# New slots for a tile's work in a 1024-step recurrence, with a shorter order of operations in two norms

## The chip, the cores and the metric

One core of one Trainium2 chip runs the kernel. The metric is the device time of one execution in microseconds, given as the median of several runs. The profile is of one execution, taken by the hardware profiler.

## The reference

Six layers act on x, 4 sequences of 1024 tokens with 128 features:

```
x = x + 0.5 * ffn(norm(x), w_up, w_down)        # "pre"
x = x + rnn(norm(x), Wi, bi, Wh, bh)            # the recurrence
x = x + 0.5 * ffn(norm(x), w_up, w_down)        # "post"
x = x + 0.5 * last_norm(norm(x))                # "norm 1"
x = x + trajectory(norm(x), guides)             # "traj"
x = x + 0.5 * last_norm(norm(x))                # "norm 2"

ffn:        ternary weights; y = gelu(rms_norm(x) @ up); rms_norm(y) @ down
rnn:        h[t] = tanh(Wi x[t] + bi + Wh h[t-1] + bh)
last_norm:  (y - mean) / sqrt(var + 1e-5) * ln_g + ln_b   (the inputs make the rest of its layer unused here)
trajectory: differences of neighbouring tokens, their length, unit vectors, dot products with 64 guides,
            softmax over the guides, a weighted sum over a window of 8 steps
```

## The kernel before

The tokens lie in 32 tiles of 128 rows: 32 time steps of 4 sequences each. The recurrence is the spine. Its step k works on 4 columns: PE adds the last product to ZP (line 879), ACT makes `guess` = tanh(ZP) (line 396), then `HF` and `h_near` from Z (lines 389, 390), DVE makes `h_lo` = HF − guess (line 476), and PE multiplies `h_near`, `guess` and `h_lo` by the parts of Wh for the next step. Each of these engines runs its queue in order.

All other work is written by hand into the gaps. While tile r is in the recurrence, iteration r holds four stages of other tiles: "pre" (norm and first ffn of tile r+1, and the input product), "first" (second ffn of tile r−1 and the first half of norm 1), "traj" (the rest of norm 1 and the trajectory of tile r−2, up to v_hi and v_lo) and "last" (window sum, norm 2 and store of tile r−3). `fill(r, par, k)` of an engine holds what it does in slot k. ACT and DVE run slot k behind their part of step k; PE runs slot k behind the products of step k+1; POOL and SP have no part in the recurrence and run the slots one after another. Whatever a slot waits for, the next step of the recurrence waits for too, on that engine.

Iterations −1 and 0 also prepare weights and guides (`first_tile`, `prepare_guides`). Behind the last step, `after_recurrence` lists the remaining stages (iteration 32: first, last, traj; 33: last, traj; 34: last) by a rank number for each stage and slot; every engine's queue takes them in this order, so it only says what stands ahead of what.

Names that matter: `n_u`, `n_ug`, `n_xb` (lines 500, 320 and 336, 366 and 329) are the two norms' (y − mean)·r, the same times half_g, and y + half_b; `n_r` is the root r that POOL makes (line 311); `diff` (line 642) is the difference of neighbouring normalised tokens, of which the earlier one comes by an SBUF to SBUF transfer (`emb_before`, line 223, "shift"); `sq_junk` (line 432) sums its squares; `mag`, `magc`, `irec`, `imag`, `c1`, `unit` (lines 652 to 666) make the unit vector; `dots`, `th`, `omt`, `rec`, `ex` are the softmax; `g_low` on POOL (line 305) subtracts the rounded part of the Gelu from the full one (`pre_g_parts`, `post_g_parts`), and `down` on PE needs it; `presd` is POOL's root for the pre block.

Of the kernel before, what the change touches and what calls it, by code (L numbers as in the profile page):

```python
# [39 lines left out]
SHIFT_SLOT = 8  # L40
TAIL_DELAY = 6


def build(nc, x, wup_t, wdown_t, wi_t, wh_t, b_i, b_h, guides, ln_g, ln_b, ident32, ident16, diag_mask,
          window_mats, window_eps, out):
    ctx = ExitStack()
    with ctx:
# [61 lines left out]
        for s in ("pre", "post"):  # L109
# [16 lines left out]
        N1 = dict(bn=sb("n1_bn", [P, 6]), mv=sb("n1_mv", [P, 3]), r=sb("n1_r", [P, 1]), u=sb("n1_u", [P, D]),  # L126
                  ug=sb("n1_ug", [P, D]), xb=sb("n1_xb", [P, D]))
        N2 = dict(bn=sb("n2_bn", [P, 6]), mv=sb("n2_mv", [P, 3]), r=sb("n2_r", [P, 1]), u=sb("n2_u", [P, D]),
                  ug=sb("n2_ug", [P, D]), xb=sb("n2_xb", [P, D]))
# [32 lines left out]
        for n in ("lnbn", "lnmv", "lnve", "lnr", "xn", "xnT", "xnhi", "xnlo", "hT", "x2",  # L162
                  "n1bn", "n1mv", "n1ve", "n1r", "n1u", "n1ug", "n1xb", "x4", "ebn", "emv", "eve", "er", "emb",
# [3 lines left out]
                  "n2u", "n2ug", "n2xb", "x6",  # L167
# [26 lines left out]
        def after_recurrence():  # L194


            placed = [(k, TILES, "first", k) for k in range(STEPS)]
            for k in range(STEPS):
                late = TAIL_DELAY if k > SHIFT_SLOT else 0
                placed.append((k, TILES, "last", k))  # L200
                placed.append((k + late, TILES, "traj", k))
                placed.append((STEPS - 1 + TAIL_DELAY + k, TILES + 1, "last", k))
                placed.append((STEPS - 1 + late + k, TILES + 1, "traj", k))
                placed.append((2 * STEPS - 1 + TAIL_DELAY + k, TILES + 2, "last", k))
            rank = {(TILES, "first"): 0, (TILES, "last"): 1, (TILES, "traj"): 2, (TILES + 1, "last"): 3,
                    (TILES + 1, "traj"): 4, (TILES + 2, "last"): 5}
            return [(r, stage, k) for _, r, stage, k in sorted(placed, key=lambda e: (e[0], rank[e[1], e[2]]))]

# [6 lines left out]
        def _(sp):  # L215
            def moves(r, par, k, only=None):
# [4 lines left out]
                if k == 7 and traj:  # L221
# [4 lines left out]
                if k == 13 and traj and r - 1 < TILES:  # L226
                    after(sp, "diff", n_b)
                    sp.dma_start(emb_before[0:BATCH, :], emb[par][P - BATCH:P, :]).then_inc(S["shift"], 16)
                if k == 14 and last:
# [6 lines left out]
            sp.dma_start(w32[:, 0, :], wup_t).then_inc(S["in_up"], 16)  # L236
            sp.dma_start(w32[:, 1, :].rearrange("p (b d) -> p b d", b=BLOCKS),
                         wdown_t.rearrange("(b p) d -> p b d", p=P)).then_inc(S["in_down"], 16)
            sp.dma_start(id32[:], ident32).then_inc(S["in_id"], 16)
# [30 lines left out]
        def _(pool):  # L270
# [42 lines left out]
            def fill(r, par, k, only=None):  # L313
                pre, first, traj, last = stages(r, only)
                n_pre, n_a, n_b, n_c = r + 2, r, r - 1, r - 2
                if k == (23 if r < 0 else 12) and r + 2 < TILES:
                    root(F["pre"]["sd"][:], F["pre"]["mv"][:, 1:3], p_half[:], "preve", "presd", r + 3)
                if k == 0 and traj:
                    after(pool, "n1u", n_b)
                    nc.gpsimd.tensor_tensor(N1["ug"][:], N1["u"][:], half_g[:], ALU.mult).then_inc(S["n1ug"], 1)  # L320
# [4 lines left out]
                if k == 5 and traj:  # L325
                    root(e_r[:], e_mv[:, 2:3], p_mhalf[:], "eve", "er", n_b)
                if k == 6 and last:
                    after(pool, "x5", n_c)
                    nc.gpsimd.tensor_tensor(N2["xb"][:], x5[:], half_b[:], ALU.add).then_inc(S["n2xb"], 1)
                if k == 8 and last:  # L330
# [3 lines left out]
                if k == 10 and last:  # L334
                    after(pool, "n2u", n_c)
                    nc.gpsimd.tensor_tensor(N2["ug"][:], N2["u"][:], half_g[:], ALU.mult).then_inc(S["n2ug"], 1)
# [6 lines left out]
                if k == 16 and r == 0:  # L343
                    root(gsm[:, 2:3], gsm[:, 0:1], p_half[0:GUIDES, 0:1], "gprep", "gps", 2)
                if k == 17:
                    if traj:
                        after(pool, "unit", n_b)
                        nc.gpsimd.tensor_tensor(vn[:], unit[:], c1[:].to_broadcast([P, D]),
                                                ALU.mult).then_inc(S["vn"], 1)
# [4 lines left out]
                if k == 19 and first:  # L354
# [26 lines left out]
        def _(act):  # L381
# [31 lines left out]
            def fill(r, par, k, only=None):  # L413
                pre, first, traj, last = stages(r, only)
                n_pre, n_a, n_b, n_c = r + 2, r, r - 1, r - 2
                if k == 4 and pre:
# [11 lines left out]
                if k == 12 and first:  # L428
                    gelu_high("post", n_a, 0)
# [728 lines left out]
```

## Time and profile before

| | before |
|---|---|
| median of 3 runs | 691.46 us (691.36 to 691.57) |
| the profiled execution | 692.29 us, span 690.5 us, clock 1.000 |
| busy share of the span | PE 77%, PE weight loads 58%, DVE 77%, ACT 71%, POOL 48% |
| chain that ended last | PE 61%, ACT 29%, DVE 3%, POOL 1% |
| DMA | 9.08 MB, 13 GB/s in the mean, nearly all in the first 17 us |

The span runs from the first to the last instruction; the execution's time holds some more on both sides. The chain that ended last follows back from the last instruction to what released it at each step. In a timeline, a row gives the start, the duration, the engine, the line, the operation with its output and inputs, and in brackets how long the engine was idle before it and who released it.

### The profile page before, as it was taken

What the parts mean: (1) busy time and instruction counts of PE and PEld (TensorE: products, weight loads), DVE (VectorE), ACT (ScalarE), POOL (GpSimd) and SP (SyncE); (2) the same over time, 40 slices, a digit from 0 to 9 for tenths busy, and PEclk for the clock granted to TensorE, in tenths of its full rate; (3) what the DMA queues carried; (4) which work ended last, traced back from release to release, by engine and by line L of the source; (5) the groups of instructions that cost most, each with busy time, mean ns of one, the idle gap of its engine ahead of it and who ended that gap; (6) DMA issues with size and microseconds to landing.
All of it is one profiled execution on the core that took longest, in us unless ns stands there. A gap on an engine that the chain in (4) does not pass through costs nothing.

```text
span 690.5 us, 21893 instructions
## 1 busy us (share of the span) xinstructions
PE 529.9 (77%) x7139; PEld 403.6 (58%) x7139; DVE 534.9 (77%) x3176; ACT 486.9 (71%) x3650; POOL 329.6 (48%) x597
## 2 busy tenths in 40 slices
PE   3677788888888888888788888887888888887631
PEld 2455566666666666666666666666666666666410
DVE  6556888887888888888888878888888878887664
ACT  1577777777777777777777777777777777777611
POOL 3244454555544555554445455554545555444342
DMA  7000000000000000000000000000000000000000
GB/s 196 7 2 6 7 5 10 9 10 9 10 6 8 9 10 9 9 9 10 6 6 9 10 9 10 9 7 9 7 9 10 9 10 9 6 8 9 9 9 11
DMA packets 15592, 9.08 MB, mean 13 GB/s; under 512 B 1330, under 2 KB 15348, under 8 KB 15476
## 3 DMA queue, kind: packets, MB, share of 16 engines
q1 hardware_dynamic: 15476, 7.67, 4.0%
q8 instruction: 56, 0.92, 0.6%
q14 instruction: 60, 0.49, 0.2%
HBM read 3.48 MB, written 2.10 MB: 8 GB/s over the span
## 4 chain that ended last, share of the span: by engine, by line
PE 61%; ACT 29%; issue 5%; DVE 3%; POOL 1%; DMA 0%; SPq 0%; POOLq 0%; DVEq 0%
PE ZP L879 15%; PE U L875 14%; ACT guess L396 10%; PE Z L875 9%; PE DN L875 8%; ACT HF L389 6%; ACT h_near L390 6%; PE TA L875 5%; PE Z L879 3%; PE TA L948 3%; ACT pre_g_parts L405 2%; PE DN L948 2%; PE ZP L875 1%; ACT pre_a_hi L400 1%; ACT xn_hi L400 1%
## 5 line engine op out<-in xcount | busy, mean ns | idle before, releaser
L875 PEld LDWEIGHTS Z<-guess,wh_parts 128*128 128x128 bf16 x3069 | 161.4, 105 | 224.5 <-issue 184.1
L396 ACT ACTIVATE guess<-ZP 128x4 f16<-128x4 f32 x1024 | 178.3, 174 | 142.3 <-PE ZP L879 132.0
L879 PE MATMUL ZP<-h_near,wh_low 128*128 128x4 f16 x1023 | 168.0, 164 | 115.5 <-ACT h_near L390 111.5
L476 DVE TENSOR_TENSOR h_lo<-HF,guess 128x4 f16<-128x4 f32 x1024 | 164.9, 161 | 106.9 <-ACT HF L389 86.5
L875 PE MATMUL Z<-guess,wh_parts 128*128 128x4 f16 x3069 | 226.3, 167 | 0.0
L390 ACT ACTIVATE h_near<-Z 128x4 f16<-128x4 f32 x1024 | 176.2, 172 | 0.0
L879 PE MATMUL Z<-h_lo,wh_low 128*128 128x4 f16 x1023 | 167.9, 164 | 0.0
L389 ACT ACTIVATE HF<-Z 128x4 f32<-128x4 f32 x1024 | 163.4, 160 | 0.2
L902 PEld LDWEIGHTS <-wh_low 128*128 128x128 f16 x1023 | 141.3, 138 | 8.0
L914 PEld LDWEIGHTS <-wh_low 128*128 128x128 f16 x1023 | 106.5, 104 | 0.0
L311 POOL TENSOR_TENSOR n_r<-n_mv,p_mhalf 128x1 f32<-128x1 f32 x64 | 39.1, 611 | 84.5 <-DVE n_mv L495 84.5
L305 POOL TENSOR_TENSOR pre_g_parts<-pre_g,pre_g_parts 128x256 f16<-128x256 f32 x64 | 43.3, 677 | 22.0 <-ACT pre_g L410 22.0
L305 POOL TENSOR_TENSOR post_g_parts<-post_g,post_g_parts 128x256 f16<-128x256 f32 x64 | 42.8, 669 | 16.6 <-ACT post_g L410 16.5
L311 POOL TENSOR_TENSOR post_rms<-post_ss,p_half 128x1 f32<-128x1 f32 x32 | 17.5, 548 | 50.9 <-DVE post_junk L522 50.9
L875 PE MATMUL DN<-down_w,pre_g_parts 128*128 128x128 f16 x256 | 37.7, 302 | 1.6 <-POOL pre_g_parts L305 1.6
L875 PE MATMUL U<-down_w,post_g_parts 128*128 128x128 f16 x256 | 37.7, 303 | 1.2 <-POOL post_g_parts L305 1.1
L875 PE MATMUL U<-post_g_parts 128*128 128x256 f16 x128 | 37.6, 399 | 0.0
L875 PE MATMUL DN<-pre_g_parts 128*128 128x256 f16 x128 | 37.5, 397 | 0.0
L500 DVE TENSOR_SCALAR n_u<-x,n_mv,n_r 128x128 f32<-128x128 f32 x64 | 27.3, 426 | 10.3 <-POOL n_r L311 10.1
L692 DVE RECIPROCAL rec<-omt 128x64 f32<-128x64 f32 x64 | 34.7, 543 | 0.0
L311 POOL TENSOR_TENSOR ln_r<-ln_mv,p_mhalf 128x1 f32<-128x1 f32 x32 | 17.6, 549 | 35.7 <-DVE ln_mv L489 35.7
L875 PE MATMUL U<-pre_a_lo,up_w 128*128 128x128 f16 x128 | 33.6, 314 | 0.0
(195 smaller groups left out, 1373.8 us busy)
## 6 DMA issues: line engine op xcount, KB each, us to landing
result<-X SPq DMA_DIRECT2D x32, 64.0 KB, 1.6
emb_before<-emb SPq DMA_DIRECT2D x32, 62.0 KB
X<-x SPq DMA_DIRECT2D x3, 512.0 KB, 6.8
emb_before<-emb SPq DMA_DIRECT2D x32, 2.0 KB
X<-x SPq DMA_DIRECT2D x1, 448.0 KB, 4.1
w<-w_up_t SPq DMA_DIRECT2D x1, 256.0 KB, 2.8
w<-w_down_t SPq DMA_DIRECT2D x1, 256.0 KB, 3.2
wmats<-window_mats SPq DMA_DIRECT2D x1, 192.0 KB, 4.7
```

The costliest lines, as they stand in the source:

```text
L305: nc.gpsimd.tensor_tensor(f["g_parts"][:, b, 1, :], f["g"][:, half * 256:half * 256 + 256].rearrange("p (b c) -> p b c", b=2), f["g_parts" ...
L311: nc.gpsimd.tensor_tensor(dst, src, exponent, ALU.pow).then_inc(S[made], 1)
L389: nc.scalar.activation(HF[:, cols], Z[par][:, cols], ACT.Tanh).then_inc(h_ready, 1)
L390: nc.scalar.activation(h_near[par][:, cols], Z[par][:, cols], ACT.Tanh).then_inc(near_ready, 1)
L396: nc.scalar.activation(guess[par][:, cols], ZP[:, cols], ACT.Tanh).then_inc(guess_ready, 1)
L476: nc.vector.tensor_tensor(h_lo[par][:, cols], HF[:, cols], guess[par][:, cols], ALU.subtract).then_inc(hlo_ready, 1)
L692: nc.vector.reciprocal(rec[:, c], omt[:, c]).then_inc(S[f"rec{half}"], 1)
L875: return nc.tensor.matmul(dst, stationary, moving, start=start, stop=stop, skip_group_check=True)
L879: return nc.tensor.add_instruction(mybir.InstMatmult(name=nc.get_next_instruction_name(), start_tensor_calc=start, stop_tensor_calc=stop, ...
L902: nc.tensor.ldweights(wh_low[:])
L914: nc.tensor.ldweights(wh_low[:])
L948: nc.tensor.transpose(dst, src, id32[:]).then_inc(S[made], 1)
```

## The change

- The names `n1_u`, `n1_ug`, `n2_u`, `n2_ug` go. DVE makes t = (y − mean)·half_g in one operation as soon as the mean is there, ahead of the root, and then x4 (norm 1) or X (norm 2) = t·r + xb in one more. POOL's multiply by half_g goes. Norm 1's aggregate and eps stand around v in slot 30, t in slot 31, x4 in slot 0.
- Most of a tile's work moves by a slot: on PE the pre transpose 3 to 2, `up` 6 and 8 to 5 and 6, the unit transpose 17 to 16, the post `down` 18 and 21 to 17 and 20; on ACT the Square 13 to 12, the post Gelus 12, 17, 19 to 13, 16, 18, u_hi 18 to 17, th 21 to 20; on DVE a_lo 5 to 4, emb 6 to 5, norm 2 by one to four slots, diff 12 to 11, magc to unit by one slot, xn_lo 25 to 26; on POOL the same where it follows, presd 12 to 10, the second post subtraction 19 to 18.
- The input product and the dot products change the order of their terms, so that those with the low part come last.
- In the prologue the identity is the third transfer, ahead of w_down; the up weights' threshold and ternary form come ahead of the sum over the down weights.
- Behind the recurrence the ranks are new. Tile 30's trajectory is spread further, and tile 31's from `diff` on starts earlier. Its unit transpose goes to another PSUM bank (`unit_bank`).

The core of the diff:

```diff
+            def behind_first(k):
+                return k + (0 if k <= 10 else 6 if k <= 17 else 7 if k <= 19 else 8 if k <= 23 else 11 if k == 24 else 12)
...
-                placed.append((k + late, TILES, "traj", k))
-                placed.append((STEPS - 1 + TAIL_DELAY + k, TILES + 1, "last", k))
-                placed.append((STEPS - 1 + late + k, TILES + 1, "traj", k))
-                placed.append((2 * STEPS - 1 + TAIL_DELAY + k, TILES + 2, "last", k))
+                placed.append((behind_first(k), TILES, "traj", k))
+                placed.append((43 + k, TILES + 1, "last", k))
+                placed.append((k + (31 if k <= 10 else 29), TILES + 1, "traj", k))
+                placed.append((60 + k, TILES + 2, "last", k))
...
+            sp.dma_start(id32[:], ident32).then_inc(S["in_id"], 16)
             sp.dma_start(w32[:, 1, :].rearrange("p (b d) -> p b d", b=BLOCKS),
                          wdown_t.rearrange("(b p) d -> p b d", p=P)).then_inc(S["in_down"], 16)
-            sp.dma_start(id32[:], ident32).then_inc(S["in_id"], 16)
...
-                if k == (23 if r < 0 else 12) and r + 2 < TILES:
+                if k == (23 if r < 0 else 10) and r + 2 < TILES:
                     root(F["pre"]["sd"][:], F["pre"]["mv"][:, 1:3], p_half[:], "preve", "presd", r + 3)
-                if k == 0 and traj:
-                    after(pool, "n1u", n_b)
-                    nc.gpsimd.tensor_tensor(N1["ug"][:], N1["u"][:], half_g[:], ALU.mult).then_inc(S["n1ug"], 1)
...
-                if k == 12 and first:
-                    gelu_high("post", n_a, 0)
-                if k == 13 and traj:
+                if k == 12 and traj:
                     after(act, "diff", n_b)
                     nc.scalar.activation(sq_junk[:], diff[:], ACT.Square, accum_out=mag2[:]).then_inc(S["mag2"], 1)
+                if k == 13 and first:
+                    gelu_high("post", n_a, 0)
...
+            def gained(dst, src, mv, need, made, n):
+                after(dve, need, n)
+                nc.vector.scalar_tensor_tensor(dst, src, mv[:, 0:1], half_g[:], ALU.subtract,
+                                               ALU.mult).then_inc(S[made], 1)
...
                 if k == 0 and traj:
-                    normalise(N1["u"][:], x3[:], N1["mv"], N1["r"][:], "n1r", "n1u", n_b)
+                    after(dve, "n1t", n_b)
+                    after(dve, "n1r", n_b)
+                    nc.vector.scalar_tensor_tensor(x4[pb][:], N1["t"][:], N1["r"][:], N1["xb"][:], ALU.mult,
+                                                   ALU.add).then_inc(S["x4"], 1)
...
-                if k == 16 and traj:
+                if k == 15 and traj:
                     after(dve, "irec", n_b)
                     nc.vector.scalar_tensor_tensor(imag[:], mag[:], MAG_EPS, irec[:], ALU.is_gt,
                                                    ALU.mult).then_inc(S["imag"], 1)
...
-                if k == 6 and pre:
+                if k in (5, 6) and pre:
+                    if r == -1 and k == 5:
+                        pe.wait_ge(S["tern"], 1)
                     for i in range(4):
-                        up("pre", r + 2, i)
+                        up("pre", r + 2, 4 * (k - 5) + i)
```

## Rows read from the trace of the kernel before

**Rows 1.** The whole chain of waits in order of time: start, duration, what.
```profile
63.86 0.46 PE U L875 x4
...
619.38 0.46 PE U L875 x4
```
**Rows 2.** Timeline of ACT, steps 7 to 10 of one tile: start, duration, instruction.
```profile
301.84 0.18 ACT L396 ACTIVATE guess<-ZP 128x4 f16<-128x4 f32 x1 [0.25 <-PE ZP L879]
...
302.40 0.39 ACT L405 ACTIVATE pre_g_parts<-U 128x256 f16<-128x256 f32 x1 [0.21 <-PE U L875]
...
303.86 0.17 ACT L396 ACTIVATE guess<-ZP 128x4 f16<-128x4 f32 x1
```
**Rows 3.** Timeline of all engines, steps 13 to 16 of the same tile.
```profile
305.27 0.67 POOL L305 TENSOR_TENSOR pre_g_parts<-pre_g,pre_g_parts 128x256 f16<-128x256 f32 x1
...
305.46 0.62 DVE L642 TENSOR_TENSOR diff<-emb,emb_before 128x128 f32<-128x128 f32 x1
...
305.69 0.17 ACT L396 ACTIVATE guess<-ZP 128x4 f16<-128x4 f32 x1
...
306.08 0.28 DVE L645 TENSOR_TENSOR X<-n_ug,n_xb 128x128 f32<-128x128 f32 x1
...
306.12 0.31 ACT L432 ACTIVATE sq_junk<-diff 128x128 f32<-128x128 f32 x1
...
307.59 0.17 ACT L396 ACTIVATE guess<-ZP 128x4 f16<-128x4 f32 x1 [0.16 <-PE ZP L879]
```
**Rows 4.** Timeline of all engines, steps 1 to 3 of the same tile.
```profile
298.25 0.34 DVE L500 TENSOR_SCALAR n_u<-x,n_mv,n_r 128x128 f32<-128x128 f32 x1 [0.25 <-POOL n_r L311]
...
298.74 0.17 ACT L396 ACTIVATE guess<-ZP 128x4 f16<-128x4 f32 x1 [0.25 <-PE ZP L879]
...
299.41 0.17 ACT L396 ACTIVATE guess<-ZP 128x4 f16<-128x4 f32 x1 [0.25 <-PE ZP L879]
```
**Rows 5.** Timeline of all engines, `guess` of steps 21 and 27.
```profile
310.66 0.17 ACT L396 ACTIVATE guess<-ZP 128x4 f16<-128x4 f32 x1 [0.25 <-PE ZP L879]
...
314.30 0.17 ACT L396 ACTIVATE guess<-ZP 128x4 f16<-128x4 f32 x1 [0.25 <-PE ZP L879]
```
**Rows 6.** Timeline of all engines, slots 14 to 16.
```profile
307.12 0.66 POOL L305 TENSOR_TENSOR post_g_parts<-post_g,post_g_parts 128x256 f16<-128x256 f32 x1
...
307.37 0.14 DVE L652 TENSOR_SCALAR magc<-mag 128x1 f32<-128x1 f32 x1
...
307.98 0.16 DVE L660 SCALAR_TENSOR_TENSOR imag<-mag,irec 128x1 f32<-128x1 f32 x1
...
308.18 0.28 DVE L666 TENSOR_SCALAR unit<-diff,imag 128x128 f32<-128x128 f32 x1
```
**Rows 7.** Timeline of all engines, prologue.
```profile
10.87 1.20 PE L875 MATMUL DN<-down_w,pre_g_parts 128*128 128x128 f16 x8 [1.62 <-POOL pre_g_parts L305]
...
17.84 0.29 PE L875 MATMUL Z<-xn_hi,wi_parts 128*128 128x128 f16 x1 [0.70 <-DVE xn_lo L504]
```
**Rows 8.** Timeline of all engines, tail.
```profile
662.99 1.06 PE L875 MATMUL U<-post_g_parts 128*128 128x256 f16 x4
...
665.06 0.42 DVE L522 SCALAR_TENSOR_TENSOR post_junk<-U,dmask 128x256 f32<-128x256 f32 x1
...
666.53 0.35 DVE L540 SCALAR_TENSOR_TENSOR x<-U,post_rs,x 128x128 f32<-128x128 f32 x1
...
666.79 0.54 DVE L692 RECIPROCAL rec<-omt 128x64 f32<-128x64 f32 x1
...
669.96 0.28 DVE L582 TENSOR_TENSOR x<-n_ug,n_xb 128x128 f32<-128x128 f32 x1
...
675.58 0.28 DVE L642 TENSOR_TENSOR diff<-emb,emb_before 128x128 f32<-128x128 f32 x1
...
688.18 0.29 DVE L645 TENSOR_TENSOR X<-n_ug,n_xb 128x128 f32<-128x128 f32 x1 [0.57 <-POOL n_ug L336]
```
**Rows 9.** Busy time by stretch: from:to, length, engines' busy time, clock, DMA share, GB/s.
```profile
673.70:674.70 1.00, 0.00 (x0) 0.00 (x0) 0.85 (x4) 0.00 (x0) 0.45 (x1) 1.00 0.22 64
```

## What I expect, and why

> **What bounds the kernel now.** I read the chain of waits in order of time first. It runs through the recurrence from about 20 us to 654 us, one tile after another: the same matmuls of U come back every 19.84 us ((619.38 − 63.86) / 28) [rows 1]. So the time is a prologue of 19 us, 32 tiles, and a tail of 36 us behind the last step. The page's busy shares (77% at most) say nothing here: each of a tile's 32 steps is a small loop PE, ACT, PE, ACT, DVE, and other work costs only where it pushes one of these links.
>
> Next comes the timeline of one tile, read by the starts of `guess`. Six quiet steps from 310.66 to 314.30 take 0.607 us each [rows 5]. 32 of them are 19.42, so a tile loses about 0.41 us. Where it is lost:
> - Steps 7 to 9: 2.02 us for three steps, 0.20 too much. ACT sits before the first Gelu, released by PE's `up` matmuls, which stand in the slot just ahead of it [rows 2].
> - Steps 13 to 15: 1.90 us, 0.08 too much. `diff` takes 0.62 us beside a subtraction on POOL and 0.28 with none [rows 3, 8]; the Square on ACT starts when it is done and pushes the next `guess`.
> - Step 2: 0.67 us, 0.06 too much. DVE waits 0.25 us for POOL's root before n_u, and h_lo stands behind it [rows 4].
> - The remaining 0.07 is rounding and steps 20 and 27, where h_lo starts a little late behind u_lo, which waits for ACT, and behind xn_lo.
>
> **The change, part by part.** The sum is made as differences against the profiled span of 690.5 us (its run took 692.29 with what lies around it) and put on the median of 691.46; the page's clock is full throughout, so no part of it is clock.
>
> *Steps 7 to 9.* `up` goes to slots 5 and 6 (from 6 and 8), four matmuls each, as before, so PE pays nothing. The transpose, a_hi and a_lo move ahead by one slot each and keep their distances. The Gelu in slot 7 finds U ready: −0.20 a tile.
>
> *Steps 13 to 15.* `diff` goes to slot 11 and the Square to 12. POOL then runs the root of presd, which works on two columns; the two-input add X ran beside that root in 0.28 [rows 3], so I take `diff` at 0.28 and the Square at no cost. Its shift transfer leaves with `emb`, one slot earlier too, and has the same six slots; it needs about 2.2 us, as an estimate from the tail, where traffic falls between 673.70 and 674.70 [rows 9] for an `emb` that ends at 672.5, and it has 3.1. −0.08. presd's root now stands on POOL ahead of the second pre subtraction, which I put at 0.17 us before PE's `down` in slot 13 asks for it: no cost, and what it costs when that cover is gone is the last rival.
>
> *Step 2, and the new norm.* n_u, POOL's multiply and the add become a DVE multiply by half_g in slot 31 and one DVE operation in slot 0; POOL loses 64 instructions. The aggregate goes ahead of v in slot 30, so the root starts 0.25 earlier and is out by the time slot 0 opens. The new wait in slot 0 has x2 and h_lo of step 1 behind it, with 0.2 us to spare. The multiply costs one more pass of about 0.26 in slot 31, where v_lo waits for ACT until then anyway. −0.06. The second norm (slots 8 and 9) is the same off the path.
>
> *Steps 20 and 27.* u_hi one slot earlier takes the wait from u_lo; xn_lo goes to slot 26, and only the last two input products wait for it. But `th` now stands in the slot right behind the `dots` matmuls and may push `guess` by 0.02. I count −0.03 together, bounds −0.05 to +0.02.
>
> *Slot 5.* `emb` now meets POOL's add xb, which beforehand met post_xs in slot 6 without a step getting longer. Between 0 and 0.05; I take +0.02.
>
> *Slot 15, the cost I expect.* imag, c1 and unit go from slot 16 to 15, while POOL's subtraction for the post block keeps slot 14. Before, that subtraction ran 307.12 to 307.78 and imag came after it, at 307.98 [rows 6]. Now imag comes about 0.28 us after POOL's start. A DVE operation with two SBUF inputs was held in just this place: `diff`, issued 0.19 after POOL's start, needed 0.34 more, so it moved 0.53 after POOL's start [rows 3]. magc, with one input, went through in 0.14 [rows 6]. imag has two inputs (mag and irec), but of one column. If it is held like `diff`, it starts 0.25 late, unit follows 0.20 behind it [rows 6], and h_lo of step 16, due 0.53 after imag's place, follows unit by 0.20: 0.25 + 0.40 − 0.53 = +0.12 to +0.14. The bounds are 0 and 0.25. I take 0.14, because the row nearest to it is `diff`, though of 128 columns. The Trainium skill, "SBUF — State Buffer", section "Who interferes with whom", says that a VectorE instruction with two SBUF inputs contends with a GpSimd instruction that reads SBUF, and that whichever starts first blocks the other entirely. The trace agrees for `diff` (0.62 against 0.28); whether one column is enough no row shows. By that rule the cost is the 0.14, without it 0.
>
> Sum for a full tile: −0.20 − 0.08 − 0.06 − 0.03 + 0.02 + 0.14 = −0.21. Tiles 0 to 2 lack some stages (−0.2, −0.2, −0.1), the last has no pre block (0.0). 28 × 0.21 + 0.5 = **−6.4 us**; without imag's wait, 30 × 0.14 more.
>
> *Prologue.* The first Gelus wait for up_w and `up`. The identity, third, stops holding PE, the up threshold comes ahead of the sum over down, and `up` starts about 0.9 earlier. But `down` at 10.87 waits for POOL's two subtractions [rows 7], and now also for down_w, whose sum and threshold went behind. DVE's two-input pass for down_w and POOL's subtraction meet; I leave 0.4 (0 to 0.8). The input product started 0.35 behind xn_hi, on xn_lo [rows 7]; three of its matmuls now go first: 0.3. **−0.7.**
>
> *Tail, tile 31's chain.* Only queue order matters here:
> - The post block's masked sum starts at 665.06, 1.0 after its last matmul (662.99 + 1.06) [rows 8], because u_lo of tile 30 stands ahead of it and waits for ACT; now it goes first. With 0.1 from the earlier front: −1.1.
> - From x3 (666.53) to x4 (669.96) is 3.43 [rows 8]. Out of it come n_u (0.34), the wait for POOL's multiply (0.57, as X shows it at 688.18) and one reciprocal of tile 30 (0.54, of which some 0.5 hold DVE), since that reciprocal now stands behind x4's statistics [rows 4, 8]: −1.4. The other stays beside the root. −0.5 more until `emb`, an estimate, as ex and ex_lo no longer stand between.
> - `diff` at 675.58 stood behind tile 30's last norm; its data were there by 674.70 [rows 8, 9]: −0.9.
> - Put in instead: v and v_lo of tile 30 ahead of magc, +0.2, beyond what `mag`'s root covers; tile 30's last norm (aggregate, eps, two passes of 0.26, a wait for the root) between tile 31's reciprocals, +0.75. Both are estimates from the durations of the same operations in the loop.
> - At the end X no longer waits 0.57 for POOL's multiply, nor for n_u (0.34): −0.9 [rows 4, 8].
> Sum −1.1 − 1.4 − 0.5 − 0.9 + 0.95 − 0.9 = **−3.9**, bounds −2.8 to −4.7.
>
> Total: −6.4 − 0.7 − 3.9 = −11.0: 691.46 − 11.0 = **680.5 us**.
>
> **The rivals.**
> - *imag isn't held.* One column may be too short to matter, as magc wasn't [rows 6]. Then 4.2 us more are won: 676.3. For it: no one-column operation was ever seen held. Against: `diff`.
> - *A second meeting in slot 5.* post_den, also two inputs of one column, is issued within 0.02 us of xb's start on POOL; in the old order xb came a slot later. If POOL is first, den, emb and h_lo of step 6 go 0.13 later in 29 tiles: +3.8, 684.3.
> - *The tail gives only 1 us*, because the shift transfer or a tile 30 operation takes the place of what is removed: 683.4.
> - *Slower.* presd's root on POOL comes ahead of the second pre subtraction. POOL is in order, so if x6 on DVE (slot 9, two inputs) and POOL hold each other, the subtraction slips and PE stalls at `down` in slot 13, with all of the recurrence behind it. The first 0.17 of slip are free, and about 0.2 more in PE's slot; each 0.1 beyond costs 3 us. It decides from a slip of 0.7 us: 0.33 a tile, 10.3 us, and the gain is gone. A slip of 0.8 gives 693. For it: POOL runs root, subtraction, root, subtraction there without a gap. Against: x6 starts ahead of the subtraction and lasts 0.35.
>
> **How the numbers follow.** Forecast 0.45, imag free 0.25, slot 5 as well 0.18, weak tail 0.08, slower 0.04. The range takes in the first four with the bounds of the tail: 675 to 685.5. About 0.2% is what a measurement of this kernel tells from no change. Faster 0.95, same 0.02, slower 0.03.
>
> **What would show it.** In the new trace the Gelu of slot 7 has no idle time before it and `diff` takes 0.28. imag's row tells the main question: about 0.4 us long, with a step 16 of 0.74, or 0.16 with all steps at 0.61. x4 in the tail follows x3 by 2.0. The tile period should read 19.63 (19.49 if imag is free, 19.76 with slot 5). A period above 19.84, or idle PE ahead of `down` waiting for POOL, would prove the sum wrong.

## The result and the profile after

The changed kernel takes **679.65 us** (679.53 to 680.10, four runs) beside 691.46 (691.36 to 691.57): a ratio of 0.983, with an interval of 0.9817 to 0.9842. The forecast was 680.5. The profiled execution took 679.53 us with a span of 677.7. The span fell by 12.8 us and the median by 11.8, because the first profiled execution of the kernel before lay 0.8 above its own median; a second one (e4, below) has a span of 689.6 and is what the stretches here are set against.

Of the three stretches, with every number read from the starts of `guess` and `h_lo` in the two profiles:

| stretch | before (e4) | after | difference | forecast |
|---|---|---|---|---|
| to the first `guess` | 19.09 | 18.54 | −0.55 | −0.7 |
| first to last `guess` | 633.79 | 625.46 | −8.33 | −6.4 |
| end of the last `h_lo` to the span's end | 36.28 | 33.28 | −3.00 | −3.9 |

So the sum was right to within 0.9 us by the medians, but it gave the loop 1.9 us too little and the tail 0.9 us too much.

The chain of waits of the changed kernel, in order of time (start, duration, what), answers to [rows 1]:

```profile
98.92 0.45 PE TA L886 x4
...
294.18 0.46 PE TA L886 x4
```

Ten tiles take 195.26 us, so a tile takes 19.53 us and not 19.84. Next, ACT in steps 7 to 10 of the tile that begins at 292.89, from the timeline (start, duration, instruction, idle time before it), beside [rows 2]:

```profile
297.13 0.17 ACT L393 ACTIVATE guess<-ZP 128x4 f16<-128x4 f32 x1 [0.25 <-PE ZP L890]
...
297.37 0.39 ACT L402 ACTIVATE pre_g_parts<-U 128x256 f16<-128x256 f32 x1
...
298.96 0.17 ACT L393 ACTIVATE guess<-ZP 128x4 f16<-128x4 f32 x1
```

The Gelu pass has no wait for PE ahead of it, and the three steps take 1.83 us, no longer 2.02. Slots 11 to 16 of that tile, all engines, beside [rows 3] and [rows 6]:

```profile
299.76 0.70 POOL L315 TENSOR_TENSOR pre_sd<-pre_mv,p_half 128x2 f32<-128x2 f32 x1
...
299.95 0.28 DVE L653 TENSOR_TENSOR diff<-emb,emb_before 128x128 f32<-128x128 f32 x1
...
302.10 0.67 POOL L309 TENSOR_TENSOR post_g_parts<-post_g,post_g_parts 128x256 f16<-128x256 f32 x1 [0.50 <-ACT post_g L407]
...
302.38 0.40 DVE L668 SCALAR_TENSOR_TENSOR imag<-mag,irec 128x1 f32<-128x1 f32 x1
...
302.83 0.28 DVE L674 TENSOR_SCALAR unit<-diff,imag 128x128 f32<-128x128 f32 x1
...
303.21 0.17 ACT L393 ACTIVATE guess<-ZP 128x4 f16<-128x4 f32 x1
...
303.92 0.17 ACT L393 ACTIVATE guess<-ZP 128x4 f16<-128x4 f32 x1
```

`diff` is down to 0.28 us, as POOL runs the root of presd beside it (`pre_sd`, 299.76 to 300.46). imag, of one column, is 0.40 us long behind POOL's post subtraction, and the one long step of the tile follows it: 0.71 us from 303.21 to 303.92. The prologue, beside [rows 7]:

```profile
7.13 0.26 PE L886 MATMUL U<-pre_a_hi,up_w 128*128 128x128 f16 x1 [1.32 <-DVE pre_a_lo L507]
...
9.47 1.04 DVE L781 SCALAR_TENSOR_TENSOR down_w<-w,thr,wtmp 128x512 f16<-128x512 f32 x1
...
10.56 1.03 PE L886 MATMUL DN<-down_w,pre_g_parts 128*128 128x128 f16 x8 [2.10 <-DVE down_w L781]
```

`up` starts at 7.13, but `down` then waits for down_w, whose last pass takes 1.04 us beside POOL's subtractions (the same pass for up_w took 0.75), and starts only 0.3 us earlier than before. The input product starts at 17.05, 0.06 after xn_hi. The tail, beside [rows 8]:

```profile
654.09 0.42 DVE L525 SCALAR_TENSOR_TENSOR post_junk<-U,dmask 128x256 f32<-128x256 f32 x1
...
655.57 0.35 DVE L543 SCALAR_TENSOR_TENSOR x<-U,post_rs,x 128x128 f32<-128x128 f32 x1
...
656.00 0.45 POOL L363 TENSOR_TENSOR n_xb<-x,half_b 128x128 f32<-128x128 f32 x1 [0.85 <-DVE x L543]
656.01 0.52 DVE L689 TENSOR_SCALAR omt<-th 128x128 f32<-128x128 f32 x1
...
657.87 0.35 DVE L578 SCALAR_TENSOR_TENSOR x<-n_t,n_r,n_xb 128x128 f32<-128x128 f32 x1
...
659.62 0.34 DVE L497 TENSOR_SCALAR emb<-x,e_mv,e_r 128x128 f32<-128x128 f32 x1 [0.20 <-POOL e_r L315]
...
662.53 0.29 DVE L653 TENSOR_TENSOR diff<-emb,emb_before 128x128 f32<-128x128 f32 x1 [1.69 <-DMA emb_before<-emb]
```

The masked sum follows the last post product (which ends at 654.05) at once, and x4 follows x3 by 2.30 us, where it was 3.43.

### The profile page after: what moved, and what is told of

Same layout as the page of the kernel before. It is cut to its first block, busy times and chain, and to the rows that moved or that the text cites. A ratio compares the mean times of both kernels' runs of the same rounds, so it can differ in the third digit from the quotient of the medians.

```text
span 677.7 us, 21892 instructions
## 1 busy us (share of the span) xinstructions
PE 526.1 (78%) x7139; PEld 401.1 (59%) x7139; DVE 537.4 (79%) x3176; ACT 485.3 (72%) x3650; POOL 297.5 (44%) x533
## 4 chain that ended last, share of the span: by engine, by line
PE 59%; ACT 32%; issue 4%; DVE 3%; DMA 1%; POOL 1%; POOLq 0%; SPq 0%; DVEq 0%
PE U L886 15%; PE ZP L890 13%; ACT guess L393 10%; PE DN L886 8%; PE Z L886 7%; ACT HF L386 7%; ACT h_near L387 6%; PE TA L886 5%; PE TA L959 5%; PE Z L890 3%; PE DN L959 2%; PE ZP L886 1%; ACT post_g L407 1%; ACT xn_hi L397 1%; ACT post_a_hi L397 1%
## 5 line engine op out<-in xcount | busy, mean ns | idle before, releaser
L387 ACT ACTIVATE h_near<-Z 128x4 f16<-128x4 f32 x1024 | 173.4, 169 | 0.0
L315 POOL TENSOR_TENSOR n_r<-n_mv,p_mhalf 128x1 f32<-128x1 f32 x64 | 35.1, 549 | 67.5 <-DVE n_mv L492 67.5
L309 POOL TENSOR_TENSOR pre_g_parts<-pre_g,pre_g_parts 128x256 f16<-128x256 f32 x64 | 45.0, 704 | 32.4 <-ACT pre_g L407 32.4
L315 POOL TENSOR_TENSOR post_sd<-post_mv,p_half 128x2 f32<-128x2 f32 x32 | 22.4, 699 | 60.7 <-DVE post_mv L486 60.7
L886 PE MATMUL U<-post_a_lo,up_w 128*128 128x128 f16 x128 | 33.6, 314 | 0.0
```

Of the source, the lines that this page charges most:

```text
L309: nc.gpsimd.tensor_tensor(f["g_parts"][:, b, 1, :], f["g"][:, half * 256:half * 256 + 256].rearrange("p (b c) -> p b c", b=2), f["g_parts" ...
L315: nc.gpsimd.tensor_tensor(dst, src, exponent, ALU.pow).then_inc(S[made], 1)
L387: nc.scalar.activation(h_near[par][:, cols], Z[par][:, cols], ACT.Tanh).then_inc(near_ready, 1)
L886: return nc.tensor.matmul(dst, stationary, moving, start=start, stop=stop, skip_group_check=True)
```

## The experiments

The code of the edits is shortened: `...` stands for lines left out, and most updates of semaphores at the ends of lines are left out as well.

### imag alone (e1)

```
-  nc.vector.scalar_tensor_tensor(imag[:], mag[:], MAG_EPS, irec[:], ALU.is_gt, ALU.mult)
+  nc.vector.tensor_scalar(imag[:], mag[:], MAG_EPS, irec[:], ALU.is_gt, ALU.mult)
```

> The changed kernel with one instruction replaced: imag = (mag > eps) * irec is a tensor_scalar with irec as its per-partition scalar, where it was a scalar_tensor_tensor with two tensors from SBUF; the value is the same. The theory on record says that imag lies 0.40 us long behind POOL's post subtraction (POOL 302.10 to 302.77, imag 302.38 to 302.78) because both of its inputs are SBUF tensors. If so, imag is 0.15 to 0.20 us long at the same place in the slot, the step from guess 303.21 to 303.92 shrinks from 0.71 to 0.61 us, the tile from 19.53 to 19.43 us, and 30 tiles give 679.65 - 3.0 = 676.7 us. The rival, that any small operation of VectorE is held while that subtraction runs, whatever it reads, leaves imag at about 0.40 us and the time at 679.6 us.

**677.07 us** (676.96 to 677.13), 2.6 faster. The durations of imag over all tiles (ns: least, median, most; first and last start) in the changed kernel, and then in this run:

```profile
L668 DVE SCALAR_TENSOR_TENSOR imag<-mag,irec x32: 159/399/402, 68.1 to 664.5; 128x1 f32<-128x1 f32 x32
```
```profile
L668 DVE TENSOR_SCALAR imag<-mag,irec x32: 202/204/215, 68.1 to 661.8; 128x1 f32<-128x1 f32 x32
```

The timeline of this run at the same place in a tile:

```profile
301.10 0.67 POOL L309 TENSOR_TENSOR post_g_parts<-post_g,post_g_parts 128x256 f16<-128x256 f32 x1 [0.50 <-ACT post_g L407]
...
301.38 0.20 DVE L668 TENSOR_SCALAR imag<-mag,irec 128x1 f32<-128x1 f32 x1
...
301.60 0.17 ACT L393 ACTIVATE guess<-ZP 128x4 f16<-128x4 f32 x1 [0.16 <-PE ZP L890]
...
302.21 0.17 ACT L393 ACTIVATE guess<-ZP 128x4 f16<-128x4 f32 x1
```

POOL's subtraction begins 0.28 us ahead of imag as before; with irec as its scalar instead of a second tensor, imag takes 0.20 us, and the step is 0.61. It takes 0.20 to 0.22 in all 32 tiles, also in the two where the old form stood clear of POOL and took 0.16, so 0.20 is the length of the new form and nothing of the hold is left. The form with two tensors thus brought the hold of 0.25 us; the edit changes the kind of instruction together with the operand, and no run parts these two. The gain is 2.6 and not 3.0: the loop from the first to the last `guess` fell by 2.7 us, 0.09 a tile and not 0.10, and prologue and tail came out 0.1 longer.

### What carries the gain: up, the first norm, the tail's order (e2, e5, e3), and what doesn't (e7, e4)

```
-                if k in (5, 6) and pre:
+                if k in (6, 8) and pre:
...
-                        up("pre", r + 2, 4 * (k - 5) + i)
+                        up("pre", r + 2, 2 * (k - 6) + i)
```

> The changed kernel with one move undone: the eight up products of the pre FFN stand in slots 6 and 8 of TensorE again, as in the kernel before, and not in 5 and 6. The theory says that the first two Gelu passes (slots 7 and 9) then wait for the up products again and make steps 7 to 10 longer: 0.20 us a tile by the terms on record, over 31 tiles 6.2 us, so 685.9 us and a tile of 19.73 us. The rival is that the Gelu passes find their products anyway since the low part of the pre activations comes a slot earlier in the changed kernel: then the time stays at 679.6 us.

**686.23 us** (686.08 to 686.32), 6.6 slower. ACT's timeline, the same three steps:

```profile
300.17 0.17 ACT L393 ACTIVATE guess<-ZP 128x4 f16<-128x4 f32 x1 [0.25 <-PE ZP L890]
...
300.73 0.38 ACT L402 ACTIVATE pre_g_parts<-U 128x256 f16<-128x256 f32 x1 [0.21 <-PE U L886]
...
302.19 0.17 ACT L393 ACTIVATE guess<-ZP 128x4 f16<-128x4 f32 x1
```

The Gelu waits 0.21 us for U again, and 2.02 us pass as in [rows 2]. The tile is 19.73 us: +0.205 for 31 tiles is 6.4, as the term said.

The first norm alone, put into the kernel before:

```
-   normalise(N1["u"][:], x3[:], N1["mv"], N1["r"][:], "n1r", "n1u", n_b)
+   nc.vector.scalar_tensor_tensor(x4[pb][:], N1["t"][:], N1["r"][:], N1["xb"][:], ALU.mult, ALU.add)
...
-   nc.gpsimd.tensor_tensor(N1["ug"][:], N1["u"][:], half_g[:], ALU.mult)
...
+   nc.vector.scalar_tensor_tensor(N1["t"][:], x3[:], N1["mv"][:, 0:1], half_g[:], ALU.subtract, ALU.mult)
```

> The kernel before with one part of the change alone: the first norm multiplies by half_g ahead of the root (t in slot 31, x4 in slot 0 as one instruction, no multiplication on POOL), and the aggregate and the variance's instruction stand one instruction earlier for it; all else as before. The theory on record gives it the excess of step 2 and nothing else: 0.66 us becomes 0.607, so 0.055 us a tile and 1.6 us over 29 tiles, and 0.3 to 1.0 us in the tail, where x4 is on the chain: 691.5 - 2.3 = 689.2 us (688.7 to 689.7). The rival is that the slot's stall only passes to its neighbour, because t takes 0.34 us of VectorE in slot 31: then step 31 or 0 grows by as much and the time stays within 0.5 us of 691.5, the tail's share aside.

**689.19 us** (689.12 to 689.43) beside 691.40: 2.2 faster, ratio 0.9968 (0.9955 to 0.998). `guess` at both ends of step 2, of the tile that begins at 296.53:

```profile
297.74 0.17 ACT L393 ACTIVATE guess<-ZP 128x4 f16<-128x4 f32 x1 [0.25 <-PE ZP L882]
...
298.35 0.17 ACT L393 ACTIVATE guess<-ZP 128x4 f16<-128x4 f32 x1 [0.25 <-PE ZP L882]
```

Step 2 takes 0.61 us where [rows 4] shows 0.67; no neighbour grew.

The tail's order was undone by giving `after_recurrence` the ranks of the kernel before:

```
-                placed.append((behind_first(k), TILES, "traj", k))
-                placed.append((43 + k, TILES + 1, "last", k))
+                placed.append((k + late, TILES, "traj", k))
+                placed.append((STEPS - 1 + TAIL_DELAY + k, TILES + 1, "last", k))
...
```

> The changed kernel with the order of the work behind the recurrence put back: the ranks of the kernel before (six steps of delay for the later part of tile 30, no other shifts), all else as changed. The tail, from the last h_lo to the span's end, took 36.3 us before and 33.2 us after. If the order alone is worth what the record says of it (the masked sum 1.1, the way from x3 to x4 and to emb, the last norm behind the reciprocals), the tail is 2 to 3 us longer and the time 681.7 to 682.7 us, while the loop does not move. If the shorter norms and the moved slots gave the tail its gain by themselves, the time stays within 0.5 us of 679.65.

**681.82 us** (681.63 to 681.97), 2.2 slower; the loop's tile stayed at 19.54, and the tail is 35.0 us. Of the 3.0 us that the tail gained, 1.8 are order, a little less than the 2 to 3 expected; in this profile the first `guess` also came 0.3 us later, with the same prologue.

```
             sp.dma_start(w32[:, 0, :], wup_t).then_inc(S["in_up"], 16)
-            sp.dma_start(id32[:], ident32).then_inc(S["in_id"], 16)
             sp.dma_start(w32[:, 1, :].rearrange("p (b d) -> p b d", b=BLOCKS),
                          wdown_t.rearrange("(b p) d -> p b d", p=P)).then_inc(S["in_down"], 16)
+            sp.dma_start(id32[:], ident32).then_inc(S["in_id"], 16)
```

> The changed kernel with the identity sent fourth again, behind down's weights; TensorE's wait for it stays where the change put it, ahead of the first transposition. In the kernel before, that transposition began at 5.60 us, when the identity had landed; in the changed kernel at 5.36 us, behind pre_xs, which ends at 5.21. If the third place matters, the transposition is at about 5.6 us and the first guess 0.1 to 0.3 us later than 18.54; if what counts is only that the product for the threshold no longer stands behind the wait, the first guess stays where it was. The time moves by less than 0.3 us either way.

One run of 679.52 us. The timeline of PE in the prologue:

```profile
5.43 0.18 PEld L959 LDWEIGHTS DN<-id,pre_xs 128*128 128x128 f32 x1 [0.21 <-DMA id<-ident]
```

The weight load waits for the identity until 5.43, and the transposition begins at 5.46, 0.10 later than in the changed kernel. The first `guess` is at 18.66; over the runs that share this prologue it lies between 18.54 and 18.86. The identity's place is worth nothing that shows. What is left for the prologue's gain is PE's wait, which no longer stands ahead of everything on PE, and the ternary form of the up weights, whose last pass starts at 6.03 us and no longer at 7.41; no run undoes either.

> The kernel before once more, nothing changed, for a second profile. Its first profiled execution took 692.29 us, 0.83 above the median of 691.46. If that came from the clock that the profiled execution was granted in the tail, a second profile with another clock there shows another tail, and the loop from the first to the last guess is 634.4 us again; if the loop itself differs by some tenths, the excess was in the tiles.

691.42 us, span 689.6, clock 1.000 in both profiles of the kernel before. Its tile is 19.82 us, in the first profile 19.84: of the 0.9 us between the spans 0.6 lie in the loop and 0.2 in the prologue. The granted clock, equal in both, doesn't tell them apart; what does stays open.

### The second norm and the moved slots (e6, e9, e10)

The record has the second norm "off the path". Undone alone in the changed kernel:

```
-  gained(N2["t"][:], x5[:], N2["mv"], "n2mv", "n2t", n_c)
-  nc.vector.scalar_tensor_tensor(tile_of(r - 3), N2["t"][:], N2["r"][:], N2["xb"][:], ALU.mult, ALU.add)
+  normalise(N2["u"][:], x5[:], N2["mv"], N2["r"][:], "n2r", "n2u", n_c)
...
+                if k == 9 and last:
+                    nc.gpsimd.tensor_tensor(N2["ug"][:], N2["u"][:], half_g[:], ALU.mult)
...
```

> The changed kernel with the second norm in its old form: normalised behind the root in slot 9, the multiplication by half_g on POOL behind the first pre subtraction, the sum with half_b in slot 12, the store of the tile three slots later; all else as changed. The record says that the shorter second norm lies off the path, so by it the time stays at 679.6 us (within 0.7, since the norm of the last tile is 0.4 to 0.8 us longer in the tail). The rival, drawn from the profile of the changed kernel: POOL's queue is full there (pre subtraction 299.06 to 299.81, root 299.76 to 300.46, pre subtraction 300.43 to 301.10, mag 301.05 to 301.59), so 0.46 us of a multiplication more makes mag and with it the instruction that waits for it at the head of VectorE's slot 14 0.3 to 0.45 us late, and every h_lo behind it: 0.2 to 0.4 us a tile, 29 tiles, 686 to 691 us.

**691.46 us** (691.24 to 691.90): all of the gain is gone. The timeline, slots 10 to 15 of the tile that begins at 297.57:

```profile
304.44 0.45 POOL L337 TENSOR_TENSOR n_ug<-n_u,half_g 128x128 f32<-128x128 f32 x1
...
305.57 0.66 POOL L309 TENSOR_TENSOR pre_g_parts<-pre_g,pre_g_parts 128x256 f16<-128x256 f32 x1
...
305.85 0.40 DVE L516 SCALAR_TENSOR_TENSOR pre_den<-pre_sd 128x1 f32<-128x1 f32 x1
...
306.28 0.34 PEld L887 LDWEIGHTS DN<-down_w,pre_g_parts 128*128 128x128 f16 x4 [0.23 <-POOL pre_g_parts L309]
...
306.77 0.15 DVE L661 TENSOR_SCALAR magc<-mag 128x1 f32<-128x1 f32 x1 [0.23 <-POOL mag L315]
...
306.84 0.69 DVE L500 TENSOR_SCALAR pre_xs<-X,pre_mv,pre_scale 128x128 f32<-128x128 f32 x1
```

The multiplication pushes everything behind it on POOL. PE's `down`, at 306.28, now waits 0.23 us for the second pre subtraction, with the recurrence's matmuls behind it: step 14 takes 0.87 us. magc waits 0.23 for mag, so pre_xs meets the post subtraction and takes 0.69 instead of 0.34: step 16 takes 0.87 too. imag now comes clear of POOL and takes 0.16, so step 17 is back at 0.61: two steps grow by 0.26 each and one shrinks by 0.10. A tile is 19.93 us, 0.41 more. pre_den, too, has two inputs of one column; it starts 0.28 us after the subtraction, as imag did in the changed kernel, and is as long, 0.40 us; the `h_lo` behind it still starts 0.31 us after its `guess`, as elsewhere.

Next, the slots from 11 on were put back to those of the kernel before (the post products, Gelus and subtractions with them), once with each form of the norm; slots 5 to 10 keep the new order:

```
-                if k == 11 and traj:
+                if k == 12 and traj:
                     after(dve, "shift", 32 * n_b)
...
-                if k == 15 and traj:
+                if k == 16 and traj:
                     after(dve, "irec", n_b)
...
```

> The changed kernel with diff and what follows it put back into the slots of the kernel before: diff in slot 12, Square 13, magc 15, imag and unit 16, unit's transposition 17, the post products, Gelu passes and subtractions of slots 16 to 22 one slot later, POOL's root for the next pre scale behind the second pre subtraction again. The second norm keeps its new form. With the sixth experiment this makes a table of two by two: slots old or new, second norm old or new. What is known: with new slots the new norm gives 679.65 us, the old one 691.46. In the kernel before imag was 0.15 us long in slot 16, so the 0.10 us a tile of step 17 goes away; diff in slot 12 meets the second pre subtraction on POOL again and costs 0.00 to 0.09 us in steps 13 to 15, less than before if POOL, without the multiplication, begins that subtraction earlier. So 679.65 - 3.0 + (0 to 2.6) = 676.6 to 679.3 us, a tile of 19.43 to 19.52 us; the tail may move by 0.5 us. The record's own count, by which the moved slots gain 0.08 and lose 0.14 a tile, gives 677.8.

> The run before this one with the second norm in its old form as well: normalised in slot 9, multiplied on POOL behind the first pre subtraction, added to half_b in slot 13. If the second norm lies off the path in the old slots, as the record has it for any, this is 0 to 0.09 us a tile slower than the run before (the excess of steps 13 to 15 in the kernel before) and 0.4 us in the tail: 0.4 to 3 us, and the 11.8 us that the old norm costs in the new slots come from the two changes meeting on POOL. If the old norm costs as much here, 0.3 to 0.4 us a tile, its form was the larger part of the whole gain in either order, and the record had its largest term wrong.

| | second norm new | second norm old |
|---|---|---|
| slots 11 to 23 new | 679.65 | 691.46 |
| slots 11 to 23 old | **676.92** (676.81 to 676.94) | **677.56** (677.48 to 677.67) |

With slots 11 to 23 old the second norm is off the path, as the record says: 0.64 us apart, with the same tile of 19.45. With the new ones it decides. And with the new norm the new slots cost 2.7 us. The timeline of the run with old slots and the new norm, slots 12 to 16:

```profile
299.37 0.67 POOL L309 TENSOR_TENSOR pre_g_parts<-pre_g,pre_g_parts 128x256 f16<-128x256 f32 x1 [0.47 <-ACT pre_g L408]
...
299.65 0.53 DVE L654 TENSOR_TENSOR diff<-emb,emb_before 128x128 f32<-128x128 f32 x1
...
302.08 0.16 DVE L669 SCALAR_TENSOR_TENSOR imag<-mag,irec 128x1 f32<-128x1 f32 x1
```

imag is 0.16 us long, as it stands clear of POOL again. `diff` is still held, 0.53 us, yet steps 13 to 15 have lost their excess, here and in the run with the old norm. So moving `diff` was not needed for that, nor was the new norm.

### Why the excess of steps 13 to 15 went (e11, e12)

In [rows 3] POOL's subtraction began 0.19 us ahead of `diff`; in e9 it was 0.28. What let it begin earlier? First guess: Gelu passes that no longer come late. The test builds on e5 and moves only the way to `up`, with the statistics of the embedding's norm, which make room for it:

```
-                if k == 3 and pre:
+                if k == (3 if r < 0 else 2) and pre:
...
-                if k == 6 and pre:
+                if k == (6 if r < 0 else 5) and pre:
...
```

> The kernel before with the new first norm of the fifth experiment (689.19 us) and one move more: the way to the pre FFN's up products stands one slot earlier in the tiles (transposition in slot 2, a_hi 3, a_lo 4, up 5 and 6, and of the embedding norm the statistics in slot 2, aggregate and variance in 3, which makes room for a_lo); the first tile, the slots from 9 on, the second norm and the tail are those of the kernel before. The record gives this move 0.20 us a tile (the Gelu passes of slots 7 and 9): 689.2 - 6.0 = 683.2 us, and leaves the excess of steps 13 to 15, 0.09 us a tile, which it gave to the moving of diff and Square. The theory from the last two runs is that this excess goes too, since Gelu passes that are not late let POOL begin its second subtraction 0.1 us earlier against diff: 0.29 us a tile, 689.2 - 8.7 = 680.5 us, and diff 0.53 us long as with old slots, no longer 0.62.

**683.07 us** (682.81 to 683.49). The theory of the Gelu passes falls: the move gives its 6.1 us, but the excess stays. The timeline shows why:

```profile
300.00 0.54 DVE L497 TENSOR_SCALAR n_u<-x,n_mv,n_r 128x128 f32<-128x128 f32 x1
...
300.62 0.46 POOL L333 TENSOR_TENSOR n_ug<-n_u,half_g 128x128 f32<-128x128 f32 x1 [0.16 <-DVE n_u L497]
...
301.03 0.67 POOL L305 TENSOR_TENSOR pre_g_parts<-pre_g,pre_g_parts 128x256 f16<-128x256 f32 x1
...
301.21 0.63 DVE L642 TENSOR_TENSOR diff<-emb,emb_before 128x128 f32<-128x128 f32 x1
```

POOL's multiplication for the second norm waits for n_u, which stands in slot 10 and takes 0.54 us for 0.34 beside the first pre subtraction, and the second subtraction stands behind it until 301.03. With slots 5 to 10 in the changed kernel's order n_u comes in slot 9:

```
-                if k == 10:
-                    if last:
-                        normalise(N2["u"][:], x5[:], N2["mv"], N2["r"][:], "n2r", "n2u", n_c)
+                if k == 9:
...
+                    if last:
+                        normalise(N2["u"][:], x5[:], N2["mv"], N2["r"][:], "n2r", "n2u", n_c)
```

> The kernel of the eleventh experiment (683.07 us, diff still 0.63 us long, the excess of steps 13 to 15 still there) with slots 5 to 10 in the changed kernel's order: emb in slot 5, the second norm's statistics in 6, aggregate and variance in 7, its root one place earlier on POOL, n_u in slot 9 and not 10, its multiplication on POOL right behind the first pre subtraction; diff stays in slot 12, the second norm keeps its old form. The theory that is left: in the kernel before, POOL's second pre subtraction stood behind the multiplication, which waited for n_u, and so began 0.18 us ahead of diff instead of 0.28; with n_u a slot earlier it waits for its Gelu pass alone, diff is 0.53 us long and the excess of about 0.095 us a tile goes: 683.07 - 2.8 = 680.3 us, a tile of 19.47 us. If what removed the excess in the runs with old slots was something else (the products and Gelu passes behind diff, or the order on ACT), the time stays within 0.5 us of 683.07.

**681.14 us** (680.80 to 681.43), 1.9 faster, where 2.8 was expected; the tile went from 19.57 to 19.475, as expected, and in the profiles prologue and tail gave back 0.4.

```profile
298.70 0.34 DVE L497 TENSOR_SCALAR n_u<-x,n_mv,n_r 128x128 f32<-128x128 f32 x1
...
299.53 0.45 POOL L333 TENSOR_TENSOR n_ug<-n_u,half_g 128x128 f32<-128x128 f32 x1
...
300.04 0.67 POOL L305 TENSOR_TENSOR pre_g_parts<-pre_g,pre_g_parts 128x256 f16<-128x256 f32 x1
...
300.32 0.53 DVE L643 TENSOR_TENSOR diff<-emb,emb_before 128x128 f32<-128x128 f32 x1
```

POOL's queue holds n_ug, then the subtraction, and now it starts 0.28 us ahead of `diff`. `diff` is 0.10 us shorter for it, and steps 13 to 15 lose their excess. That slots 5 to 10 remove it is shown, by one edit that moves several of their operations; that n_u is the one that counts is read from the timeline, and which of them sufficed wasn't tried.

### A version that beats both (e8)

To e1 was added an order of the tail drawn from the changed kernel's trace, by ranks alone:

```
+MOVED = {5: 6, 20: 31, 22: 35, 24: 37, 29: 40, 30: 41, 31: 42}
...
+            def last_one(k):
+                return {7: 56, 8: 58, 9: 61}.get(k, 43 + k if k <= 6 else 52 + k)
...
+                placed.append((k if k <= 5 else k + 3, TILES, "last", k))
```

> The changed kernel with imag made from one tensor, as in the first experiment, and the order behind the recurrence drawn anew from the changed kernel's own trace. Post_xs goes ahead of emb; the second norm of tile 29 goes behind the low part of the post activations; 1 - th and both reciprocals of tile 30 go behind the statistics of tile 31's first norm, into the times in which VectorE waits for POOL's roots; of v, v_hi and v_lo the first goes behind diff and the others behind Square; the second norm of tile 30 goes behind ex, out of the way of the last two reciprocals. The first part alone gave 677.07 us. From the rows, post_xs begins 0.35 us earlier, x4 follows x3 0.6 us sooner, magc no longer waits 0.2 us for v_lo, and ex comes 0.6 us sooner: 1.75 us in all, so 675.3 us (674.9 to 676.2). The rival is that each of these moves only puts the wait on the next late thing (the shift of the embedding, 2.5 us from its issue to diff, above all): then the time stays at 676.5 to 677.1 us.

**674.85 us** (674.77 to 675.31), ratio 0.9761 to the kernel before (0.9748 to 0.9775). The timeline of its tail:

```profile
652.24 0.35 DVE L549 SCALAR_TENSOR_TENSOR x<-U,post_rs,x 128x128 f32<-128x128 f32 x1
...
654.10 0.35 DVE L584 SCALAR_TENSOR_TENSOR x<-n_t,n_r,n_xb 128x128 f32<-128x128 f32 x1 [0.37 <-POOL n_r L321]
...
655.84 0.35 DVE L503 TENSOR_SCALAR emb<-x,e_mv,e_r 128x128 f32<-128x128 f32 x1 [0.21 <-POOL e_r L321]
...
658.75 0.29 DVE L659 TENSOR_TENSOR diff<-emb,emb_before 128x128 f32<-128x128 f32 x1
...
663.39 0.96 DVE L706 RECIPROCAL rec<-omt 128x64 f32<-128x64 f32 x2
664.38 0.29 DVE L716 SCALAR_TENSOR_TENSOR ex<-th,rec 128x128 f32<-128x128 f32 x1
```

x4 follows x3 by 1.86 us; the two reciprocals stand together, and ex follows 1.26 us after 1 − th, from start to start (2.12 in the changed kernel: 667.05 to 669.17). From the end of `emb` to `diff` it is still 2.6 us: this order doesn't shorten the shift.

## Why the prediction was right, and where it was not

Term by term, per full tile, the forecast against the two profiles (19.82 and 19.53):

- **Steps 7 to 9**, −0.20: measured −0.20, and e2 and e11 give it back and take it (6.6 and 6.1 us).
- **Step 2**, −0.06: −0.06; e5 shows it alone, with 0.8 us in the tail.
- **Steps 13 to 15**, −0.08: −0.09. The size was right and the cause was half of it. A new place for `diff` does remove the excess (0.28 us beside the root, as forecast); but so does the new order of slots 5 to 10, with the second norm old (e10, e12) or new (e9), and the change brings that as well. The step "`diff` goes to slot 11: −0.08" was counted as the only cure, and it isn't one that pays: it brings imag with it.
- **Steps 20 and 27**, −0.03: −0.05. `th` does push a `guess` by 0.02, and the next step gives it back, which the sum didn't allow for.
- **Slot 5**, +0.02: nothing. `emb` is held there (0.49 us) without a step growing, and post_den stays 0.15, as it starts 0.01 ahead of xb. The rival that has it held falls, but only by this order: in the one tile where POOL began first (xb at 628.33, post_den at 628.45) post_den took 0.35.
- **imag**, +0.14: the hold came as described, and e1 shows that the form with two tensors brings it; the term was too large. unit begins 0.45 us behind imag's place and h_lo 0.19 behind unit, as the working has it; its own arithmetic gave 0.12, of which the upper 0.14 was taken, and the step grows by 0.10. The rule of the Trainium skill that the forecast cites ("SBUF — State Buffer", "Who interferes with whom") thus holds for one column too.
- **"The second norm is the same off the path"**: wrong as it was put. It holds for the old slots (0.6 us, e10), not for those that the change makes (11.8 us, e6). The sum came out right because the change has both. The mechanism of the slower rival, POOL's queue slipping until PE stalls at `down`, is what e6 shows, with 0.46 us of slip and 0.23 of stall. The rival held some 0.37 of a slip to be free, which leaves 0.09; step 14 grew by 0.26. The other half of e6's price, pre_xs meeting the post subtraction, the prediction did not foresee.
- **Prologue**, −0.7: −0.55 to −0.8, by which profile of before is taken.
- **Tail**, −3.9: −3.0. The masked sum went as forecast. x3 to x4 is 2.30, not 2.0, because 1 − th stands between and is held by POOL's xb (0.52 us for 0.23). From the end of `emb` to `diff` it is 2.57, not 2.2: the estimate from the stretch of traffic left out what lies between the last bytes and the wait (here the bytes end before 662.20, 2.2 us after `emb`, and `diff` starts 0.3 later). Tile 30's norm between the reciprocals costs 0.86 instead of 0.75 (from the end of 1 − th to ex 1.89 us, 1.03 in e8).

The terms of the loop erred by 0.09 us a tile to one side and the tail by 0.9 us to the other; that 680.5 lies so near is in part this cancelling. Undoing the parts, or adding them to the kernel before, gives the account: `up` 6.1 to 6.6, first norm 2.2, order of the tail 2.2 (1.8 in the tail itself), slots 5 to 10 some 1.9, slots 11 to 23 a loss of 2.7. These parts are not independent, and their sum (10 us) is no proof of the whole.

Two things stay open. In the changed kernel step 12 of one tile takes 0.78 us (0.65 in e1, none in e2), and step 2 of another 0.69 in the runs that have both norms new; in the first, `diff` waits 0.29 us for its shift, 3.45 us after `emb` ended, where the forecast gave it 3.1; why the shift is late there isn't shown. In both places the records show transfers of instructions in the same few microseconds, but so they do in e9 around step 12 of that tile, where nothing is long. Nothing was tried on them.

## What to carry to other kernels

Whether an operation is off the path depends on the queue it stands in: test an edit undone in the new order and in the old one, since here the same norm was worth 0.6 us in one and 11.8 in the other. Before an operation moves into another slot, look at what starts on POOL in the 0.3 us ahead of it; if it must stand there, try a form with one tensor operand instead of two, as for imag, and read in the new trace whether that is held as well. And undo each part of a change that wins: one of these parts cost a quarter of what the change brought.

## What the runs showed of the chip

A VectorE operation on a single column with two tensors from SBUF is held by a POOL subtraction like a wide one: imag took 0.40 us in the changed kernel and 0.16 in e9, pre_den 0.40 in e6, and post_den 0.35 for 0.15 beside POOL's addition of xb. imag ended within 0.01 us of the end of POOL's subtraction. One tensor alone isn't free of it: `emb` took 0.49 us for 0.33, and 1 − th 0.52 for 0.23, when POOL's addition of xb had started 0.06 and 0.01 us ahead. Both are tensor_scalar instructions of 128 columns; imag as a tensor_scalar of one column was not held (e1). The Trainium skill, "SBUF — State Buffer", "Who interferes with whom", says that tensor_scalar can enter a mode that uses both ports of VectorE and then contends with GpSimd, when its operands meet the conditions for it. The rows of `emb` and 1 − th agree, and the forecast had missed it for 1 − th.

The clock granted to TensorE fell in several runs without a cost that shows. The busy time of two stretches of e9 (from:to, length, busy time of PE, PEld, DVE, ACT, POOL, granted clock, DMA share, GB/s), one ahead of the fall at about 170 us and one behind it:

```profile
80.00:160.00 80.00, 66.29 (x917) 50.89 (x917) 67.88 (x409) 61.66 (x469) 38.53 (x67) 1.00 0.03 9
200.00:280.00 80.00, 66.18 (x919) 51.14 (x919) 67.16 (x401) 62.35 (x471) 38.15 (x67) 0.50 0.04 10
```

0.50 is the lower of the two levels, 1.2 GHz. From there e9 was granted 0.50 to its end, and its tiles took 19.45 us before and after. PE's busy time was the same too, and `up` products that follow one another directly started 0.106 us apart in the median in either stretch. So these products came no faster at the higher level, and these runs don't tell what the lower level costs where they would. The four executions of the changed kernel had mean clocks of 0.957, 0.685, 0.755 and 1.0 and spans of 677.7, 678.3, 677.9 and 677.8 us.
